# Mixture of experts in one group of 23 tiles instead of two groups of 15, routed in quarters, with weighted results scattered to token order

**Profile.** How to read it: one execution, slowest core, us unless ns; L and a number is a source line. 1 busy time by engine, 2 the same in 40 slices (tenths; PEclk the granted TensorE clock), 3 DMA queues, 4 the chain that set the end, 5 groups by cost and what they waited for, 6 DMA issues and landing times. The chain is left out here.

```text
span 1269.8 us, 24630 instructions
## 1 busy us (share of the span) xinstructions
PE 891.0 (70%) x7516; PEld 624.0 (49%) x7516; DVE 876.8 (69%) x1606; ACT 766.0 (60%) x1311; POOL 369.1 (29%) x428
## 2 busy tenths in 40 slices
PE   2864997689999601999999019568669999295007
PEld 1433775456666401788887004235337667242007
DVE  4998674256666530888887648887787777566994
ACT  3973554557777401988887018844448888267774
POOL 0000002256656147710381620000267666000000
PEclk9995998889999855999999559658879999698558
DMA  9200001111110003655573200000101110000002
GB/s 323 79 1 0 1 0 37 42 30 31 33 36 6 8 31 108 203 173 166 181 208 110 62 21 1 1 0 1 47 4 40 42 40 3 1 1 0 0 0 66
DMA packets 54932, 67.71 MB, mean 53 GB/s; under 512 B 5673, under 2 KB 32329, under 8 KB 54730
## 3 DMA queue, kind: packets, MB, share of 16 engines
q1 hardware_dynamic: 50616, 58.04, 15.0%
q0 software_dynamic: 4096, 8.40, 2.3%
q10 hardware_dynamic: 146, 0.36, 0.1%
HBM read 34.66 MB, written 22.02 MB: 45 GB/s over the span
## 5 line engine op out<-in xcount | busy, mean ns | idle before, releaser
L1024 DVE TENSOR_REDUCE attention<-psum 128x16 f32<-128x1232 f32 x64 | 92.3, 1441 | 100.3 <-PE psum L1155 100.3
L1104 ACT ACTIVATE attention<-psum 128x512 f32<-128x512 f32 x192 | 111.0, 595 | 36.1 <-PE psum L1162 35.7
L1162 PE MATMUL psum<-pack,attention 128*128 128x128 f32 x768 | 113.6, 285 | 6.6 <-ACT attention L1104 1.5
L1178 PE MATMUL psum<-attention 128*32 128x128 f32 x3072 | 111.8, 279 | 6.3
L1085 ACT ACTIVATE attention<-attention 128x1232 f32<-128x1232 f32 x64 | 78.8, 1232 | 45.8 <-DVE attention L1027 45.7
L958 POOL MEMSET attention<- 128x3072 f32 x2 | 5.3, 2660 | 338.8 <-POOLq L477 187.5
L1162 PEld LDWEIGHTS psum<-pack,attention 128*128 128x128 f32 x768 | 83.7, 143 | 30.5 <-issue 16.2
L1588 PE MATMUL psum<-experts_split 128*128 128x512 f32 x240 | 97.1, 405 | 1.0 <-DVE experts_split L1460 0.4
L1027 DVE TENSOR_TENSOR attention<-psum,attention 128x1232 f32<-128x1232 f32 x64 | 92.2, 1441 | 2.9
L1590 PE MATMUL psum<-experts_split 128*128 128x512 f32 x240 | 94.1, 392 | 0.0
L1589 PE MATMUL psum<-experts_split 128*128 128x512 f32 x240 | 93.8, 391 | 0.0
(11 more groups left out here) (306 smaller groups left out, 2374.1 us busy)
## 6 DMA issues: line engine op xcount, KB each, us to landing
experts<-in_w_moe SPq DMA_DIRECT2D x30, 260.0 KB, 3.6
sorted_h<-time_mix SPq DMA_DIRECT2D x30, 256.0 KB, 3.0
experts<-sorted_h SPq DMA_DIRECT2D x30, 256.0 KB, 3.9
experts<-in_w_moe SPq DMA_DIRECT2D x30, 256.0 KB, 2.7
sorted_y<-experts SPq DMA_DIRECT2D x30, 256.0 KB, 3.8
attention<-attention SPq DMA_DIRECT2D x16, 154.0 KB
attention<-kv SPq DMA_DIRECT2D x16, 154.0 KB
pack<-in_pack SPq DMA_DIRECT2D x1, 2364.5 KB, 12.7
```

Source lines behind the costliest of these rows:

```text
L1024: dve.tensor_reduce(by_group(mx[:, n % 2].unsqueeze(2))[:, :, :, 0], scores, AX.X, ALU.max).then_inc(d.sem, 1)
L1104: act.activation(pT[:, k], bank(4 + (NK * n + k) % 2), ACT.Copy).then_inc(af.sem, 1)
L1162: last = pe.transpose(bank(4 + (NK * n + k) % 2)[:, grp * T:(grp + 1) * T], prob[:, n % 2, grp * GS + 128 * k:grp * GS + 128 * k + 128], m ...
L1178: last = pe.matmul(bank(6 + n % 2)[rows, at:at + T], lhs[:, k, rows], pT[:, k, grp * T:(grp + 1) * T], start=(k == 0), stop=(k == NK - 1))
```

**Timings so far.**

- median of 3 runs: 1270.69 us (1269.87 to 1272.11)
- profiled execution's own time: 1271.58 us
- its span: 1269.8 us
- mean granted TensorE clock: 0.844
- busy: PE, DVE, ACT, POOL: 891.0 us (70%), 876.8 us (69%), 766.0 us (60%), 369.1 us (29%)
- DMA, whole program: 67.71 MB, mean 53 GB/s
- scatter of rows, L1357, 64 DMAs: 68.3 us busy, 1067 ns each
- gather to x_norm, L1366, 32 DMAs: 40.5 us busy, 1266 ns each
- store of a tile, 256 KB: 3.8 us from issue to landing
- load of a tile's rows, 256 KB: 3.9 us
- load of a tile's weights, 256 and 260 KB: 2.7 and 3.6 us

**Computes.**

```python
def _L0_ffn_ref(x, router_w, w_fc, b_fc, w_proj, b_proj):   # E, C, H = 8, 128, 512
    TOP_K = 2
    ...
    logits = xf @ router_w.T
    probs = jax.nn.softmax(logits, axis=-1)
    topk_probs, topk_idx = jax.lax.top_k(probs, TOP_K)
    topk_probs = topk_probs / jnp.sum(topk_probs, axis=-1, keepdims=True)
    combine = jnp.zeros((N, E), dtype=x.dtype).at[jnp.arange(N)[:, None], topk_idx].add(topk_probs)
    h = gelu_new(jnp.einsum('nc,ech->neh', xf, w_fc) + b_fc)
    out = jnp.einsum('neh,ehc->nec', h, w_proj) + b_proj
    y = jnp.einsum('nec,ne->nc', out, combine)
    return y.reshape(B, T, C)
...
x = x + _L0_attn_ref(_layernorm(x), ...)
x = x + _L0_xattn_ref(_layernorm(x), ctx_1024, ctx_1024, ...)
x = x + _L0_ffn_ref(_layernorm(x), L0_ffn_router_w, L0_ffn_w_fc, L0_ffn_b_fc, L0_ffn_w_proj, L0_ffn_b_proj)
x = x + _L1_attn_ref(_layernorm(x), ...)
...
```

**Modification.** All 32 batches form one group of 23 tiles (16 and 7). The rows' buffer has a fixed region of 8 tiles for each expert and one more tile of zeros, 65 in all, and its rows have 132 words in place of 128: the row's place in the result, the code of its first expert, its second share and the difference of the shares travel with it. Routing goes by quarters of 8 batches; running counts, kept in a prefix sum and carried from quarter to quarter, give the slots, so that a quarter's scatters can be issued before the next one is routed. Which expert and which tile of the buffer each of the 23 tiles takes is computed after the last quarter. In the loop VectorE works out from the extra words where each of the tile's rows goes and its weight, and multiplies the result by the weight on its way out of PSUM; GpSimd scatters each tile with four indirect DMAs of 128 rows to a buffer in token order, in place of the plain store. At the end eight plain DMAs of 512 KB read that buffer, and VectorE adds the two contributions to x by chunks of four batches. The clearing in the first stage writes 65 tiles of 264 KB instead of 30 of 256 KB.

```diff
-            for n in range(NT):
-                at = n % TILES * TILE
-                sp.dma_start(sorted_h[n // TILES][at:at + TILE, :].rearrange("(p j) c -> p (j c)", j=CH), zeros).then_inc(cleared, 16)
-            sp.wait_ge(cleared, NT * 16)
+            for n in range(SPOTS):
+                sp.dma_start(sorted_h[n * TILE:(n + 1) * TILE, :].rearrange("(p j) c -> p (j c)", j=CH), zeros).then_inc(cleared, 16)
+            sp.wait_ge(cleared, SPOTS * 16)
...
-GROUPS = 2
-GB = B // GROUPS
+RQ = 4
+RB = B // RQ
 TILE = W
-TILES = GB * T * 2 // TILE + E - 1
-NT = GROUPS * TILES
-MOE_CONST = [("tri", T), ("keep_b", B * E), ("keep_e", GROUPS * E), ("steps", 4), ("tile_no", TILES)]
+ROW = C + 4
+SPOTS = E * B * T // TILE + 1
+SPOTS_OF_ONE = B * T // TILE
+NT = (2 * B * T + E * (TILE - 1)) // TILE
+DUMP = NT * TILE
+MOE_CONST = [("tri", T), ("place", B), ("expert_base", E), ("keep", E * (RB + 1)), ("steps", SPOTS_OF_ONE), ("tile_no", NT), ("unused", NT * CH)]
...
+            def load_fc(n):
                 it, p = turn_of(n)
-                sp.wait_ge(scattered[n // TILES], GB * 2 * 16)
-                sp.wait_ge(eh.sem, eh.done(it - 1, f"t{p}"))
-                sp.dma_start(raw_h[:, p], tile_of(sorted_h, n)).then_inc(h_loaded[p], 16)
                 sp.wait_ge(df.sem, df.done(it - 1, f"w{p}"))
                 e = sp.value_load(expert_of[0:1, n:n + 1], min_val=0, max_val=E - 1)
                 sp.dma_start(raw_f[:, p], w_moe[bass.ds(e, 1), :, 0:W].rearrange("a p w -> p (a w)")).then_inc(f_loaded[p], 16)
+
+            def load_rows(n):
+                it, p = turn_of(n)
+                if n == 0:
+                    sp.wait_ge(scattered, B * 2 * 16)
+                sp.wait_ge(eh.sem, eh.done(it - 1, f"t{p}"))
+                sp.wait_ge(dq.sem, dq.done(it - 1, f"weight{p}"))
+                at = sp.value_load(spot_of[0:1, n:n + 1], min_val=0, max_val=SPOTS - 1)
+                spots = sorted_h.rearrange("(s p j) c -> s p (j c)", p=128, j=CH)
+                sp.dma_start(raw_h[:, p].rearrange("p j c -> p (j c)"), spots[bass.ds(at, 1)].rearrange("a p w -> p (a w)")).then_inc(h_loaded[p], 16)
...
+            load_fc(0)
+            load_proj(0)
+            load_fc(1)
+            load_rows(0)
+            load_rows(1)
+            for n in range(1, NT):
+                load_proj(n)
+                if n + 1 < NT:
+                    load_fc(n + 1)
+                    load_rows(n + 1)
+
+            for p in range(2):
+                sp.wait_ge(stored[p], (NT + 1 - p) // 2 * CH * 16)
+            results = sorted_y[DUMP:, :].rearrange("(b t k) c -> t b k c", t=T, k=2)
+            for c in range(NCH):
+                sp.dma_start(back_rows[c], results[:, c * CH:(c + 1) * CH]).then_inc(back[c], 16)
...
         @block.gpsimd
         def _(pool):
-            pool.wait_ge(r.sem, r.done(0, "slots"))
-            for g in range(GROUPS):
-                for b in range(g * GB, (g + 1) * GB):
+            for q in range(RQ):
+                pool.wait_ge(ds.sem, ds.done(q, "slots"))
+                for b in range(q * RB, (q + 1) * RB):
                     for k in range(2):
-                        pool.indirect_dma_start(sorted_h[g], bass.IndirectOffsetOnAxis(slots[:, k, b:b + 1], 0), h_rows[:, b, :],
-                                                None).then_inc(scattered[g], 16)
-            for g in range(GROUPS):
-                pool.wait_ge(scattered[g], GB * 2 * 16)
-            for g in range(GROUPS):
-                for p in range(2):
-                    pool.wait_ge(stored[p], ((g + 1) * TILES + 1 - p) // 2 * 16)
-                for b in range(GB):
-                    for k in range(2):
-                        pool.indirect_dma_start((back_a, back_b)[g][:, k, b, :], None, sorted_y[g],
-                                                bass.IndirectOffsetOnAxis(slots[:, k, g * GB + b:g * GB + b + 1], 0)).then_inc(back[0 if g == 0 else 1 + b // 4], 16)
+                        pool.indirect_dma_start(sorted_h, bass.IndirectOffsetOnAxis(slots[:, k, b:b + 1], 0), h_rows[:, b, :],
+                                                None).then_inc(scattered, 16)
+            for n in range(NT):
+                it, p = turn_of(n)
+                pool.wait_ge(dy.sem, dy.done(it, f"r{p}"))
+                for j in range(CH):
+                    pool.indirect_dma_start(sorted_y, bass.IndirectOffsetOnAxis(dest[:, n, j:j + 1], 0), y_rows[:, p, j, :],
+                                            None).then_inc(stored[p], 16)
...
+            def normed(q):
+                for c in (2 * q, 2 * q + 1):
+                    for b in range(c * CH, (c + 1) * CH):
+                        last = norm.scaled(dve, h_rows[:, b, 0:C], b, 1)
+                    last.then_inc(norm.dve.sem, 1)
+
+            def top_two(q):
+                def after(name):
+                    dve.wait_ge(dt.sem, dt.done(q, name))
+
+                dve.wait_ge(er.sem, er.done(0, f"logits{q}"))
...
+                dve.tensor_tensor(chosen[q][:, :, 1:].rearrange("p e b -> p b e"), one[q][0], one[q][1], ALU.add).then_inc(dt.sem, 1)
+                carry = passing[q - 1][:, :, RB] if q else part["keep"].rearrange("p (e b) -> p e b", e=E)[:, :, 0]
+                dve.tensor_copy(chosen[q][:, :, 0], carry).then_inc(dt.sem, 1)
+                after("carry")
+                dve.tensor_tensor_scan(passing[q].rearrange("p e b -> p (e b)"), part["keep"], chosen[q].rearrange("p e b -> p (e b)"), 0.0,
+                                       ALU.mult, ALU.add).then_inc(dt.sem, 1)
...
+                dve.wait_ge(er.sem, er.done(0, f"ranks{q}"))
+                dve.tensor_tensor(slot_all[q], ranks(q)[:, :, 0:RB].rearrange("p e b -> p b e"),
+                                  part["expert_base"].unsqueeze(1).broadcast_to([128, RB, E]), ALU.add).then_inc(ds.sem, 1)
+                after("all")
+                for k in range(2):
+                    dve.tensor_tensor(picked[q][:, k], one[q][k], slot_all[q], ALU.mult).then_inc(ds.sem, 1)
+                after("picked2")
+                dve.tensor_reduce(where[q], picked[q], AX.X, ALU.add).then_inc(ds.sem, 1)
+                after("where")
+                dve.tensor_copy(slots[:, :, q * RB:(q + 1) * RB], where[q]).then_inc(ds.sem, 1)
...
+            normed(0)
+            normed(1)
+            top_two(0)
+            normed(2)
+            find_slots(0)
+            top_two(1)
+            normed(3)
+            find_slots(1)
+            for q in (2, 3):
+                top_two(q)
+                find_slots(q)
+            find_tiles()
+            dve.wait_ge(dn.sem, dn.done(0, "codes"))
...
             def rows(it, p, final=False):
                 dve.wait_ge(eb.sem, eb.done(it, f"b{p}"))
-                dve.wait_ge(stored[p], it * 16)
-                dve.tensor_copy(y_rows[:, p].rearrange("p j c -> p (j c)"), bank(7)).then_inc(dy.sem, 1)
+                dve.wait_ge(stored[p], it * CH * 16)
+                dve.wait_ge(dq.sem, dq.done(it, f"weight{p}"))
+                mine = weight[:, bass.ds(it * 2 + p, 1), :].rearrange("p a j -> p (a j)")
+                dve.tensor_tensor(y_rows[:, p], bank(7).rearrange("p (j c) -> p j c", j=CH), mine.unsqueeze(2).broadcast_to([128, CH, C]),
+                                  ALU.mult).then_inc(dy.sem, 1)
+
+            def places(it, p):
+
+                at = bass.ds(it * 2 + p, 1)
+                places, mine, theirs = dest[:, at, :].rearrange("p a j -> p (a j)"), weight[:, at, :].rearrange("p a j -> p (a j)"), code_of[:, at]
+                dve.wait_ge(h_loaded[p], it * 16 + 16)
+                dve.scalar_tensor_tensor(to[:, p], raw_h[:, p, :, C + 1], theirs, raw_h[:, p, :, C], ALU.is_equal, ALU.add).then_inc(dq.sem, 1)
+                dve.wait_ge(dq.sem, dq.done(it, f"to{p}"))
+                dve.tensor_tensor(places, to[:, p], part["unused"].rearrange("p (n j) -> p n j", j=CH)[:, at, :].rearrange("p a j -> p (a j)"),
+                                  ALU.max).then_inc(dq.sem, 1)
+                dve.scalar_tensor_tensor(mine, raw_h[:, p, :, C + 1], theirs, raw_h[:, p, :, C + 3], ALU.is_equal, ALU.mult).then_inc(dq.sem, 1)
+                dve.wait_ge(dq.sem, dq.done(it, f"mine{p}"))
+                dve.tensor_tensor(mine, mine, raw_h[:, p, :, C + 2], ALU.add).then_inc(dq.sem, 1)
...
-            skewed(dve, NT // 2, 2, (1, bias), (0, low), (-2, rows), (1, proj_low), (2, rows_low), (2, fc_low))
-
-            n = 0
-            for g in range(GROUPS):
-                rows_back = (back_a, back_b)[g]
-                for i in range(GB // 4):
-                    if g == 0:
-                        dve.wait_ge(back[0], GB * 2 * 16)
-                    else:
-                        dve.wait_ge(back[1 + i], 8 * 16)
-                    for k in range(2):
-                        if k:
-                            dve.wait_ge(joined, n)
-                        for b in range(i * 4, i * 4 + 4):
```

(158 more changed lines are left out.)

183 lines of the change are left out of this document (78 added, 105 removed).

**Predicted.** The prediction took the tile loop to be bound by TensorE: start at 531, plus 154 and 3 us, end near 688, done at 717 to 719 against 746.4, a gain of 28 us, so 1243 us, range 1229 to 1260.

**After the run.** Change in run time: -2.3%.

The changed kernel takes 1242.7 us (median of 4 runs, 1241.38 to 1243.32) against 1271.4 us for the kernel before on the same chip: a ratio of 0.9772, 95% interval 0.9755 to 0.9789, or 28.7 us less. The span of the profiled execution went from 1269.8 to 1239.6 us. The forecast was 1243 us.

The account below looks back on a forecast made before the run.

Parts of the forecast that it names:

- The seven tiles are worth 44 us, all on the path: Expert loop: seven tiles removed at 6.3 us between back transposes save 44 us, all on the path.
- The loop starts 30 us later, since all 64 scatters of rows must be out: Before the loop: first scatter near 446, 83 us for 64 scatters, 2 for landing; start at 531, a loss of 30 us.
- VectorE's four small operations a tile add 3 us: In the loop: four small VectorE operations a tile go into about 0.8 us of slack, adding 3 us.
- The last scatters and their landing take 7 us from the loop's end at 688 us: After the loop, ending near 688 us: last scatters and their landing take 7 us before the first read.
- Joining takes 4 us for the first read and 18 for eight chunks: End of the stage: first read 4 us, eight joins at 2.3 us 18; done at 717 to 719 us.
- The gain of the stage passes to the next one unchanged: From the experts' stage to the next: the gain of 28 us lies on the serial path.
- Clearing 17 MB instead of 8 is hidden: First stage: clearing 17 MB instead of 8 runs under it and should be hidden.
- The way to the slower side: In the loop: scatters take 1.79 + 0.3 us, a tile 8.4, the loop 48 more; about 1288 us; slower given 0.06.

**Why the time came out as forecast, and which step was mis-sized.**

The main cause of the 28.7 us is that the expert loop has 23 tiles instead of 30. With seven empty tiles put back and nothing else changed the kernel took 1290.8 us, 48.1 us more than 1242.7 and 18 us more than the kernel before the change (one run). In its trace the loop is 46.2 us longer. That gain is larger than the whole, and it pays for a loop that starts later. The two traces divide the stage so:

| stretch | before, us | after, us | difference |
|---|---|---|---|
| first norm to the loop's first transposes | 428.94 to 501.01 = 72.1 | 428.19 to 530.18 = 102.0 | +29.9 |
| to the last transposes back | to 697.69 = 196.7 | to 686.11 = 155.9 | -40.8 |
| to the next stage's first operation | to 750.45 = 52.8 | to 721.72 = 35.6 | -17.2 |

The sum is -28.0 us; with 0.75 us gained ahead of the stage and 1.5 behind it that is the 30.2 us between the spans of the two profiled executions, of which the medians show 28.7. The rest of the program behind the stage took 517.6 to 520.8 us over the traces of both kernels and the edits of the second, so the 1.5 us cannot be put down to the change.

The third stretch gives 17.2 us. In the kernel before, the second group's results came back by 32 gathers on GpSimd, one after another, and only after its last tile:

```profile
L1366 POOL DMA_INDIRECT experts<-sorted_y,experts x32: 940/944/1042, 701.8 to 740.7; - x32
```

These took 39.8 us. In the changed kernel 14.2 us pass from the last back transposes to the first of eight plain reads and 20.4 from there to the last statistics. That is read from the two traces; no run puts the gathers back.

*The seven tiles are worth 44 us, all on the path.* Right: in the traces the loop is 40.8 us shorter with a slower pace in it, and the tiles put back made it 46.2 us longer.

*The loop starts 30 us later, since all 64 scatters of rows must be out.* Right in cause and in sum, with two terms off that cancel. The first scatter was forecast near 446 us and seen at 444.55. For 64 scatters I had 83 us; at 1.27 us each they take 81, since the routing beside them did not slow them. For what follows I had 2 us of landing; it is 4.5, because after the landing (the last scatter's record ends at 525.3, the first load of rows is issued at 527.4) the tile's rows still have to be loaded before the first transposes at 530.18. The start was forecast at 531. That the count of scatters sets it is shown by two runs. With 32 scatters more, to a buffer that nothing reads, the kernel took 1283.4 us, 40.7 us more, or 1.27 us a scatter (one run; its loop started 39.1 us later). With the first scatter held back until all four quarters were routed it took 1260.8 us, 18.1 us more, and its loop started 17.0 us later.

*VectorE's four small operations a tile add 3 us.* Right in kind and about in size. VectorE was busy for 17.57 of 20 us before and for 19.02 after, and the transposes back went from 6.35 to 6.5 us apart. With one plain store in place of each tile's four scatters the pace stayed at 6.4 to 6.5 us; with the small operations taken out too it was 6.35 to 6.38, the loop 1.7 us shorter (152.0 against 153.7) and the time 1229.7 us against 1231.8.

*The last scatters and their landing take 7 us from the loop's end at 688 us.* This is the step that was mis-sized. I priced one tile's four scatters, as if GpSimd were free when the last tile comes. But as the loop empties, TensorE gives out the last three tiles 3.8 and 2.7 us apart, while four scatters last 5.04 us even undisturbed. The last transposes ended at 686.7 us; VectorE waited 4.35 us for a buffer, its last multiply ended at 691.0, and the first read was issued at 700.35: 13.6 us where I had 7. With one plain store for each tile's four scatters the kernel took 1231.8 us, 10.9 us less, and only 4.1 us lay between the start of the last transposes back and the first read, where the scatters made it 14.2. The last two tiles were then 1.47 us apart, and 1.48 before the change, so the 2.7 us was itself in part a wait behind GpSimd. The forecast had looked at GpSimd's pace in mid-loop only, where 1.58 us a scatter would just keep up with TensorE; it nearly did, at 1.6.

*Joining takes 4 us for the first read and 18 for eight chunks.* The first read took 4.1 us, the eight joins 16.3 (704.45 to 720.76).

*The gain of the stage passes to the next one unchanged.* It grew by 3.1 us, and that hid the miss. The last statistics ended at 720.76 us and not at 717: 6.6 us were lost as the loop emptied, 1.3 won back by its end at 686.7 instead of 688 and 1.7 by the joins. But the next stage's first operation came 0.96 us after them; before the change it came 4.05 us after (746.40 to 750.45). In these lines of the kernel before GpSimd is the last to come, 8.15 us after its last gather:

```profile
740.65 0.95 POOL L1366 DMA_INDIRECT experts<-sorted_y,experts  x1 [0.30 <-issue]
749.75 0.11 POOL L1683 MEMSET state_space<- 128x8 f32 x1 [8.15 <-POOLq L1316]
```

In the changed kernel GpSimd had its last scatter over 20 us before the end. There, and in all six edits of the changed kernel, the next stage starts 0.96 us after the last statistics. So 3.1 us came from there that the sum did not have, against 3.8 us by which the statistics were late. The total, forecast at 1243 us, is right to 0.3 us because the two nearly cancel, and that is luck. That GpSimd was the cause of the 4.05 us is read from the order of the traces and not tested by itself, and what it does in the 8.15 us the trace does not show.

*Clearing 17 MB instead of 8 is hidden.* It ran on: from 40 to 80 us the DMA share is 0.62 where it was 0.00, and VectorE is busy for 39.65 us of these 40 in both kernels.

*The way to the slower side, scatters of 2.1 us each beside the loop.* It did not come. (Its price of 48 us on top of 1243 is 1291 and not 1288, unless VectorE's 3 us are taken out.) The longest lasted 1.93 us plus 0.3 of issue, but only two of each four were long. The kernel before had shown this already, in its gathers beside the loop, while the DMA engines moved 217 GB/s:

```profile
644.03 1.56 POOL L1366 DMA_INDIRECT x_norm<-sorted_y,experts  x1 [0.30 <-issue]
645.90 0.95 POOL L1366 DMA_INDIRECT x_norm<-sorted_y,experts  x1 [0.30 <-issue]
647.15 0.94 POOL L1366 DMA_INDIRECT x_norm<-sorted_y,experts  x1 [0.30 <-issue]
648.40 1.68 POOL L1366 DMA_INDIRECT x_norm<-sorted_y,experts  x1 [0.30 <-issue]
```

What makes them long is VectorE's cast of 128x1024, or the order of work that it brings: in 20 of the changed kernel's 23 tiles a scatter of 1.34 to 1.93 us ended 0.21 to 0.23 us after it, and with the cast on ScalarE none in mid-loop lasted over 1.2 us, the pace went back to 6.35 us and the kernel took 1238.1 us, 4.6 us less. That a scatter ends 0.23 us after some VectorE instruction is by itself no proof that this one held it; what counts is that the long ones went with the cast. Part of these 4.6 us is VectorE's own relief, and the runs do not divide it. The Trainium skill, page "SBUF — State Buffer", section "SBUF: two separate sides", says that GpSimd cannot write the descriptors of its DMAs while VectorE runs a copy in a mode that takes the port pair shared by both; the trace agrees in that the scatters of 1.78 to 1.93 us were gone when the cast left VectorE. The Trainium skill, page "SBUF — State Buffer", section "A bandwidth-pool intuition that's wrong (but worth ruling out)", puts the end of the block about 115 ns after VectorE's; here it is 0.21 to 0.23 us from the end of the cast to the end of the scatter's record.

**What to carry to other kernels.**

Where one engine feeds each item of a loop with several small DMAs, price it twice: at the loop's pace and in the drain, the last tiles as the loop empties, where items come out closer together and a pace that just kept up falls behind; here that was 10 us in a loop of 156. Indirect DMAs of 128 rows followed each other on GpSimd by 1.25 to 1.27 us here at best. Ahead of a loop that waits for all of them, starting them early was worth its full length (17 us in the trace, 18 in the time), and by this price each one fewer should be worth 1.27 us; no run took any away. Tiles that only pad are the first thing to count: each cost 6.6 us of the loop here.

**What the runs showed of the hardware that was not expected.**

- Scatters are stretched beside certain VectorE instructions and not by the load in general: 1.78 to 1.93 and 1.56 us beside the cast and what follows it, 0.96 us otherwise, in a fixed pattern for each tile. Moving one instruction of 0.69 us from VectorE to ScalarE removed both long ones; which instruction held the second is open.
- One instruction's place moves the pattern: while long scatters stood in each tile, four scatters took 6.5 us from start to start, the loop's own period, so GpSimd looked as if it set a pace that VectorE's small operations set. It took the kernel with a plain store in the loop, whose pace stayed at 6.4 to 6.5 us, to tell the two apart.
- GpSimd came to the next stage 8.15 us after its last gather in the kernel before, and the next stage began 4.05 us after the last statistics; where GpSimd had been done for over 20 us, in the changed kernel and all its edits, it began 0.96 us after them.
